# Six PSUM banks in one pool for a state-space scan, with one state sum behind each scan

### What is the reference?

```python
xz = jnp.einsum('bld,ed->ble', hidden_states, in_proj_w)
x, z = jnp.split(xz, 2, axis=-1)
xp = jnp.pad(x, ((0, 0), (K - 1, 0), (0, 0)))
xc = _silu(sum(conv1d_w[:, k] * xp[:, k:k + l, :] for k in range(K)))      # K = 4 taps
dt_r, Bc, Cc = split(xc @ x_proj_w)                                        # 128, N = 16, N = 16
delta = softplus(einsum('blr,dr->bld', dt_r, dt_proj_w) + dt_proj_bias)
def step(h, inp):                                                          # over the 64 positions
    h = h * exp(delta_t[..., None] * A) + (delta_t * x_t)[..., None] * B_t[:, None, :]
    y_t = einsum('bdn,bn->bd', h, C_t)                                     # sum over the 16 states
y = (y + xc * D_param) * _silu(z)
return einsum('bld,ed->ble', y, out_proj_w)
```

### Which lines change?

The pool of banks has six, for turned states, the convolution and the pieces alike; a plan made ahead of time gives each use the bank that is to be left first. TensorE turns all four tiles right behind a step's first piece. ScalarE's scaling for the convolution's last tap is written back to the projection's own bank, and the taps add to it there. VectorE does one sum behind each scan, and the taps stand behind the third scan and its sum. Code for moving sums to other engines, which was switched off (`SHIFTED = ()`), is gone. Cut to its core:

```diff
-BANKS = 2
-TURNED = 3
+BANKS = 6
...
+def order_of(j, m):
+    pieces = [piece for piece in at_step(j, m) if name_and_number(piece)[0] in EMPTIED]
+    return pieces[:1] + list(range(TB)) + pieces[1:]
...
 class Use:
-    def __init__(self, uses, by_act):
-        self.by_act = by_act
-        self.bank = len(uses) % BANKS
-        self.last = uses[-BANKS] if len(uses) >= BANKS else None
-        uses.append(self)
+    def __init__(self, last_of, left):
+        self.bank = min(range(BANKS), key=lambda bank: last_of[bank].left if last_of[bank] else -1)
+        self.last = last_of[self.bank]
+        self.left = left
+        last_of[self.bank] = self
...
+def left_at(step, name, place):
+    if name == "h":
+        return step + 1 + (place + 1) / TB if (step + 1) % NST else step + 1
+    if name == "x":
+        return step + 1.7
+    if name == "turn":
+        return step + (place + 2) / TB
+    if name in EMPTIED_BY_DVE:
+        return step + 1
+    return step + (1.4 if place == 0 else 1.9)
...
-    hT = [ps(f"hT{s}", [P, HT * P]) for s in range(TURNED)]
-    conv_sum = ps("conv_sum", [P, BLK])
     banks = [ps(f"bank{i}", [P, BLK]) for i in range(BANKS)]
...
     def turned_in(j, m, t):
-        return hT[(j * SUMS + TB * m + t) % TURNED]
+        return banks[STATE_USES[j, m, t].bank]
... TensorE
-            def take(at, i=0):
-                use = at.uses[i]
-                if use.last is not None:
-                    pe.wait_ge(act_emptied if use.last.by_act else dve_emptied, use.last.place + 1)
+            def take(use):
+                last = use.last
+                if last is not None and last.kind == "h":
+                    pe.wait_ge(sum_done, last.place)
+                elif last is not None and last.kind == "x":
+                    pe.wait_ge(conv_step, last.summed)
+                elif last is not None:
+                    pe.wait_ge(act_emptied if last.kind == "act" else dve_emptied, last.place + 1)
                 return banks[use.bank]
...
-                    for piece in mine[:1]:
-                        piece_of("body", j, piece)
-                    turn_h(j, m, range(0, TURNED))
-                    for piece in mine[1:]:
-                        piece_of("body", j, piece)
-                    turn_h(j, m, range(TURNED, TB))
+                    for piece in order_of(j, m):
+                        if piece in range(TB):
+                            turn_h(j, m, piece)
+                        else:
+                            piece_of("body", j, piece)
... ScalarE, conv_in
-                if section == "body" or e:
-                    act.wait_ge(conv_step, at.block * ((TAPS - 1) * DT) + (TAPS - 1) * e)
-                nc.scalar.mul(conv_sum[:], banks[at.bank][:], ch[:, e, W0 + TAPS - 1:W0 + TAPS]).then_inc(act_emptied, 1)
+                nc.scalar.mul(banks[at.bank][:], banks[at.bank][:], ch[:, e, W0 + TAPS - 1:W0 + TAPS]).then_inc(act_emptied, 1)
... VectorE
-                part = conv_sum[:].rearrange("p (b l) -> p b l", b=BB)
+                part = banks[at.bank][:].rearrange("p (b l) -> p b l", b=BB)
...
-                        elif i % RING == RING - 1:
-                            for t in range(i - RING + 1, i + 1):
-                                add_state(j, g, n - 1, t)
+                        else:
+                            add_state(j, g, n - 1, i)
+                        if m and i == HT // 2:
+                            for piece in at_step(j, m - 1):
+                                if name_and_number(piece)[0] == "x":
+                                    piece_of("body", j, piece)
...
-                    if m:
-                        for piece in at_step(j, m - 1):
-                            if name_and_number(piece)[0] == "x":
-                                piece_of("body", j, piece)
```

More of the change, by code:

```diff
@@ L93, in at_step, with sums @@
     return [piece for piece in LINE[m] if runs(j, piece)]
-class Use:
-    def __init__(self, uses, by_act):
-        self.by_act = by_act
-        self.bank = len(uses) % BANKS
-        self.last = uses[-BANKS] if len(uses) >= BANKS else None
-        uses.append(self)
+def sums(j, m, t):
+    return (j * STEPS + m) * TB + t + 1
+def order_of(j, m):
+    pieces = [piece for piece in at_step(j, m) if name_and_number(piece)[0] in EMPTIED]
+    return pieces[:1] + list(range(TB)) + pieces[1:]
+class Use:
+    def __init__(self, last_of, left):
[3 more added lines that the diff above has]
+        last_of[self.bank] = self
     def filled(self, full, emptied):
@@ L107, in filled @@
         self.place = emptied
[L110 to L116, removed]
-    full, emptied = 0, {True: 0, False: 0}
[L118 to L134, removed]
+def left_at(step, name, place):
[8 more added lines that the diff above has]
+    return step + (1.4 if place == 0 else 1.9)
@@ new lines, with banks_used @@
+SECTIONS = [("ahead", 0, [(m, AHEAD[m:m + 1]) for m in range(len(AHEAD))])]
+SECTIONS += [("body", j, [(m, order_of(j, m)) for m in range(STEPS)]) for j in range(NBLK)]
+SECTIONS += [("after", NBLK, [(m, AFTER[m:m + 1]) for m in range(len(AFTER))])]
+def banks_used():
+    last_of = [None] * BANKS
+    of, of_state = {}, {}
+    full, emptied = 0, {True: 0, False: 0}
+    for section, j, steps in SECTIONS:
+        for m, todo in steps:
+            step = j * STEPS + m - (len(AHEAD) if section == "ahead" else 0)
+            for place, piece in enumerate(todo):
+                if section == "body" and piece in range(TB):
+                    use = Use(last_of, left_at(step, "h", piece))
+                    use.filled(None, sums(j, m, piece))
+                    use.kind = "h"
+                    of_state[j, m, piece] = use
+                    continue
+                name, i = name_and_number(piece)
+                if name not in EMPTIED:
+                    continue
+                if name in HALVED and i % 2:
+                    uses = of[section, j, piece] = of[section, j, f"{name}{i - 1}"]
+                    uses[0].left = left_at(step, name, place)
+                else:
+                    count = HT if name == "turn" else 1
+                    uses = of[section, j, piece] = [Use(last_of, left_at(step + (name in HALVED), name, d if name == "turn" else place))
+                                                    for d in range(count)]
+                if name in HALVED and i % 2 == 0:
+                    continue
+                by_act = name in EMPTIED_BY_ACT
+                for use in uses:
+                    use.filled(full, emptied[by_act])
+                    use.kind = "x" if name == "x" else "act" if by_act else "dve"
+                    if name == "x":
+                        use.summed = (TAPS - 1) * ((0 if section == "ahead" else j + 1) * DT + i + 1)
+                    full += 1
+                    emptied[by_act] += 1
+    return of, of_state
@@ L137, in step_of @@
 def step_of(piece):
     return next(m for m, pieces in enumerate(LINE) if piece in pieces)
-USES_OF = uses_by_piece()
+USES_OF, STATE_USES = banks_used()
 class Place:
@@ L154, in __init__ @@
             self.full = use.number
-            if use.by_act:
+            if use.kind != "dve":
                 self.act = use.place
@@ L158, in __init__ @@
                 self.dve = use.place
[L161 to L183, removed]
 def turned_bc(block):
@@ L191 @@
 STREAMED = {"x", "z", "out", "xa", "w"}
-STREAM = [(section, j, piece) for section, j, pieces in SECTIONS for piece in pieces
-          if name_and_number(piece)[0] in STREAMED]
+STREAM = [(section, j, piece) for section, j, steps in SECTIONS for _, todo in steps for piece in todo
+          if piece not in range(TB) and name_and_number(piece)[0] in STREAMED]
 TILE_OF = {use: n for n, use in enumerate(STREAM)}
@@ L265, in mamba @@
     xam = x2_sb[:, 1, :]
-    stage = sb("stage", [P, len(SHIFTED), HT * P]) if SHIFTED else None
     ids_i = x2_sb[:, 0, 0:BATCH].bitcast(I32)
@@ L326, in mamba @@
     sum_done = sem("sum_done")
-    scaled = {t: sem(f"scaled{t}") for t in SHIFTED}
-    added = {t: sem(f"state_added{t}") for t in SHIFTED}
     c_copied = sem("c_copied")
@@ L332, in mamba @@
     DBX0, SCAN0 = RING * HT, HT
-    ADDED = 16
     SKIP0, Y0 = 1, HT
@@ L448, in _ @@
         def _(pe):
-            def take(at, i=0):
-                use = at.uses[i]
-                if use.last is not None:
-                    pe.wait_ge(act_emptied if use.last.by_act else dve_emptied, use.last.place + 1)
+            def take(use):
[6 more added lines that the diff above has]
+                    pe.wait_ge(act_emptied if last.kind == "act" else dve_emptied, last.place + 1)
                 return banks[use.bank]
             def cond(at, c):
-                bank = take(at)
+                bank = take(at.uses[0])
                 pe.wait_ge(x_full, at.block * (32 * CONDS) + 32 * (c + 1))
@@ L486, in rank_proj @@
                 if part == 0:
-                    take(at)
```

(37 more changed lines are left out.)

### What did one profiled run look like?

One profiled execution on the slowest core, in us unless ns is written; L12 is line 12 of the kernel. 1 busy time (PEld: TensorE's weight loads), 2 busy tenths in 40 slices (PEclk: granted clock), 3 DMA queues, 4 the chain that ended last, 5 costly groups with the idle time before them and its releaser, 6 DMA issues. The chain is left out here.

```text
span 2016.5 us, 28338 instructions
## 1 busy us (share of the span) xinstructions
PE 1707.2 (85%) x7908; PEld 1247.5 (62%) x7908; DVE 1481.7 (73%) x1981; ACT 804.5 (40%) x1190; POOL 1054.7 (52%) x823
## 2 busy tenths in 40 slices
PE   3857778598788888886867888999979999999998
PEld 2335444464445554445544454777869998999997
DVE  0379999999899999999999950567725566656564
ACT  0456556466566465564564421100012323323222
POOL 0069559787489595697886753000014443434343
PEclk9967988699898789996988879999989999999999
DMA  4212211222113222122222243211216665665664
GB/s 97 70 44 57 71 42 43 69 81 89 63 59 121 61 72 89 58 75 78 63 84 62 85 141 115 67 63 63 86 37 139 159 162 140 154 163 129 163 170 69
DMA packets 131940, 184.19 MB, mean 91 GB/s; under 512 B 23313, under 2 KB 81441, under 8 KB 128609
## 3 DMA queue, kind: packets, MB, share of 16 engines
q1 hardware_dynamic: 109200, 132.52, 20.6%
q0 software_dynamic: 17856, 44.85, 11.5%
q10 hardware_dynamic: 4720, 4.86, 0.9%
HBM read 277.64 MB, written 38.15 MB: 157 GB/s over the span
## 5 line engine op out<-in xcount | busy, mean ns | idle before, releaser
L1093 POOL TENSOR_TENSOR arena_kept<-arena_kept,b_all 128x512 f32<-128x512 f32 x512 | 638.0, 1277 | 251.1 <-DVE arena_kept L980 221.7
L980 DVE TENSOR_TENSOR_SCAN arena_kept<-da,arena_kept 128x512 f32<-128x512 f32 x512 | 597.7, 1205 | 36.8 <-ACT da L834 13.0
L631 PE MATMUL hT<-ident_kept,arena_kept 128*128 128x128 f32 x2048 | 329.7, 310 | 185.6 <-DVE yacc L998 111.9
L834 ACT ACTIVATE da<-arena_kept,a_neg 128x504 f32<-128x504 f32 x512 | 345.8, 684 | 318.4 <-DVE arena_kept L980 314.9
L631 PEld LDWEIGHTS hT<-ident_kept,arena_kept 128*128 128x128 f32 x2048 | 268.1, 159 | 298.7 <-DVE arena_kept L980 230.9
L998 DVE SCALAR_TENSOR_TENSOR yacc<-hT,c_now,yacc 128x512 f32<-128x512 f32 x480 | 333.4, 734 | 19.0 <-PE hT L631 17.9
L1997 POOL DMA_INDIRECT out<-y,slots_kept x76 | 132.1, 1738 | 268.5 <-issue 194.3
L478 PE MATMUL bank<-hid,wt 128*128 128x512 f32 x512 | 253.1, 643 | 6.4 <-ACT conv_sum L684 5.4
L478 PEld LDWEIGHTS bank<-hid,wt 128*128 128x128 f32 x512 | 102.4, 210 | 118.4 <-issue 109.4
L1633 POOL DMA_DIRECT2D slots_kept<-lists_kept x1 | 0.6, 568 | 252.2 <-DVE lists_kept L1583 252.2
L539 PE MATMUL bank<-skip,wt 128*128 128x512 f32 x256 | 126.7, 644 | 2.5 <-DVE skip L929 2.5
(11 more groups left out here) (218 smaller groups left out, 3181.6 us busy)
## 6 DMA issues: line engine op xcount, KB each, us to landing
w_up_kept<-in_up_T SPq DMA_DIRECT2D x76, 1408.0 KB, 6.1
w_dn_kept<-in_dn_T SPq DMA_DIRECT2D x76, 768.0 KB, 7.4
b_all<-bt_scratch SPq DMA_DIRECT2D x128, 256.0 KB, 3.6
wt<-in_in_T SPq DMA_DIRECT2D x64, 256.0 KB, 3.0
wt<-in_out_T SPq DMA_DIRECT2D x32, 256.0 KB, 3.0
x_in<-in_x_pad ACTq DMA_DIRECT2D x16, 256.0 KB
res<-in_x_pad SPq DMA_DIRECT2D x16, 256.0 KB, 4.1
x_scratch<-res SPq DMA_DIRECT2D x16, 256.0 KB, 2.0
```

What stands on the lines that cost most here:

```text
L631: mm = nc.tensor.transpose(turned_in(j, m, t)[:, d * P:(d + 1) * P], h[:, m % RING, d, t * P:(t + 1) * P], ident[:])
L834: nc.scalar.activation(out[:, :, 1:], rows[:, :, 1:], ACT.Exp, scale=a_neg[:, d, n:n + 1]) \
L980: nc.vector.tensor_tensor_scan(h[:, n % RING, i, :], da[i % RING][:], dbx[:, i, :], 0.0, ALU.mult, ALU.add).then_inc(scan_done, 1)
L1093: nc.gpsimd.tensor_tensor(dbx[:, i, :], u[:, d, :], b_all[:, m % RING, :], ALU.mult) \
```

### What were the times without the change?

| | |
|---|---|
| time, median of 3 runs | 2017.18 us (2013.88 to 2018.59) |
| profiled execution | 2018.3 us, span 2016.5 us |
| TensorE matmul, busy | 1707.2 us (85%) |
| VectorE, busy | 1481.7 us (73%) |
| GpSimd, busy | 1054.7 us (52%) |
| ScalarE, busy | 804.5 us (40%) |
| 410 to 690 us: VectorE, TensorE, GpSimd, ScalarE busy | 261.71, 241.33, 204.37, 161.01 of 280 us |

### What was predicted before the run?

VectorE was taken to bound the kernel between the head and the state loop's end; 10 to 12 us from sums, 3 to 4 from the head, perhaps 1 from borders and tail, less some 3, gave -12: 2005 us, range 1985 to 2028.

### What happened to the run time?

New time over old: 1.0428, so slower.

| | before | changed |
|---|---|---|
| time, median of 4 runs | 2016.83 us | 2102.65 us (2102.45 to 2103.4) |
| ratio, 95% interval | | 1.0428 (1.041 to 1.0446) |
| span of the profile | 2016.5 us | 2100.8 us |
| first scan starts, from the timeline | 122.4 us | 177.0 us |
| from the first to the last scan | 1059.5 us | 1094.5 us |

The prediction was 2005 us. Of the 84.3 us by which the span grew, 54.6 lie ahead of the loop over the blocks, where the prediction looked for a small gain; 35.0 lie in the loop, and 5.3 come back behind it.

A forecast was written before the change was run, and what follows sets the result against it.

The forecast's parts named there:

- Ahead of the loop 3 to 4 us are gained: In the head, taps summed in the bank itself spare ScalarE a wait: 0.4 us a tile, eight times, 3 to 4 us.
- VectorE sets the pace in the loop: From head to end of the state loop VectorE paces; the change can only shorten its gaps, 36.8 and 19.0 us.
- The 3 us set aside for new waits: A cost term in the sum, with no place named: new waits cost some 3 us.
- the 7.8 reckoned: Away from borders in the loop, a step's four scans and four sums on VectorE were put at 7.8 us.
- The sums get 10 to 12 of 17.9 us of waiting for TensorE back: In the loop, turning all four tiles at once returns 10 to 12 of 17.9 us that sums wait for TensorE.
- The price is slack: Between a step's last scan and the first sum needing its turned tile: 1.9 us instead of 3.9, or 6.1 with taps.
- TensorE's lateness: TensorE was in projections until 2.7 us after the last scan; the earlier start was expected to remove this.
- The strongest way to the other side: In the loop, lateness stays: 1.3 us stall behind each of 24 tiles, 31 us, about 2045 us; slower overall given 0.23.

### Why was the prediction wrong?

The changed kernel took 2102.65 us against 2016.83. **The main cause lies ahead of the loop: the plan of the banks, whose stand-in of -1 for an unused bank lost against negative planned times, put every piece there into one bank.** With -100 in its place alone the kernel took 2041.14 us: 61.5 of the 86 us. **The second cause is VectorE's order of one sum behind each scan:** with the sums in pairs besides, the kernel took 2006.69 us, 34.5 us less. The taps behind the third scan worked the other way and saved 10 us; with the plan mended and VectorE's old order the kernel took 2016.49 us, no different from before.

- *Ahead of the loop 3 to 4 us are gained, 0.4 us at each of eight convolution tiles, since ScalarE's scaling no longer waits for the tile before.* This is the step that failed most: 54.6 us were lost there. The diff was read as six banks, and the rule that hands them out was not worked through for its first few uses; the -1 stood in the diff, the negative steps in the kernel. TensorE waited 3.6 us for the taps of each tile before starting the next, and its matmuls ran at half pace: eight in 6.6 us where the kernel before took 3.43 a tile. After such a wait TensorE's granted clock was at the lower of its two levels, 0.50 of full speed or 1.2 GHz (58 to 64.5 us), and it was back at 2.4 GHz only near the end of the tile (64.8 to 68 us); from 55 to 131 us its mean was 0.68, against 1.00 from 54 to 84 us before, and 1.00 from 54 to 81 us with -100 in place of -1. The Trainium skill, page TensorE: Matmul & The Clock Gate, section "A second HAM failure mode: psum-queue depth-cycling", tells of a kernel whose TensorE idles briefly between groups as it goes through PSUM banks, and whose clock swings between its two levels; the trace agrees, 0.68 with the gaps and 1.00 without, but here one bank was in use, and most matmuls ran at the lower level. By the last tap of the eighth tile 47.6 us were lost (130.4 us against 82.7), the rest in the pieces behind it, which took the same bank. Nor was the gain there to be had: with six banks in use a tile takes the 3.43 us of TensorE's own matmuls, as before, and the first scan starts at 121.3 us against 122.4.
- *VectorE sets the pace in the loop, and the change can only shorten its gaps.* That VectorE sets the pace was right, "only shorten" was not: VectorE's instructions kept their durations, and its idle time before the scans went from 36.8 to 73.6 us. The 3 us set aside for new waits had no row behind them. A step of four scans and four sums takes 7.1 us and not the 7.8 reckoned, since each starts before the one ahead has ended (pairs of scans at 501.47 and 505.02 us in the kernel before); no term of the sum hung on that.
- *The sums get 10 to 12 of 17.9 us of waiting for TensorE back.* With single sums they got back 4.6 (13.3 left). With pairs, and the plan mended, they got back 17.4 (0.5 left), but most of it turned into other waits: the scans then waited 21.6 us for ScalarE and 16.5 for TensorE, against 13.0 and 4.4 before. VectorE's five main waits, of scans and sums for the other engines, sum to 50.9 us, against 54.2.
- *The price is slack: from the last scan of a step to the first sum that needs its turned tile, 1.9 us instead of 3.9; but the earlier start of the projections removes TensorE's lateness.* The slack was counted rightly and then dismissed: the lateness stayed. At the border of two steps TensorE began to turn 3.58 us after the last scan, with single sums and with pairs alike, and the next scan could start 1.9 us after it, since ScalarE emptied a projection's bank before it made the decay. VectorE lost 2.35 us there with single sums, 1.26 to ScalarE and 1.09 to TensorE, and 0.59 with pairs. So the slack counted toward ScalarE as well, which the prediction left out: with pairs VectorE's scans waited 21.6 us for it, with single sums 36.0. With single sums one scan later, so that two scans again stand ahead of the first sum and two sums behind the last scan, 31 of the 34.5 us came back (2010.19 us), though the waits for ScalarE stayed at 31.7 us. With only the last scan ending one sum earlier, 13.8 did (2027.3 us). TensorE's granted clock in the loop was 0.86 with single sums and 0.88 with pairs; how much of the 34.5 us that is was not tried.
- *The strongest way to the other side: the lateness stays, 1.3 us behind each of 24 convolution tiles, 31 us.* The size is near the 34.5 us measured, but by luck, as the place was wrong. Timed from first scan to first scan, the 24 steps with a convolution tile's taps hold 5.2 of the 35.0 us that the loop took longer with single sums than with pairs; the second halves of the four blocks hold 31.5. Nor are the taps a source of the loss: behind the third scan they save 9.8 us with pairs and 10.1 with single sums. Why they save was not tried by itself. With the taps at the end of the step TensorE's turns waited for taps that still held a bank, 38.8 us in 18 waits with single sums and 42.4 in 22 with pairs, and with the taps behind the third scan, where the plan of banks counts on them, not once; with single sums VectorE's waits for turned tiles at its sums fell from 16.6 to 11.6 us.

The Trainium skill, page Perfetto Trace Analysis, section "Optimization Strategy", says that the same gap repeating on the engine that should be saturated can mean that there isn't room in PSUM for the next tile. The repeated gap of 3.6 us on TensorE ahead of the loop agrees so far: a tile waited for a bank, but only for the one that the plan had given it, and five stood free.

### What carries over to other kernels?

When a plan hands out buffers, write down its first few choices by hand, with the values that stand for "never used": a pool that is used as one buffer looks right in the code and shows in the trace as producer and consumer taking turns. On the engine that sets the pace, order is also slack for the others: put work that needs nothing new right behind the instruction that releases them, and ask for their result as late as the buffers allow. A wait that vanishes from another engine's list (here the 111.9 us that TensorE's turns waited for sums) is no gain until the pacing engine's own idle time falls. And a plan that counts on a place in another engine's order has to move with it.

### What did the runs show of the hardware that was not expected?

VectorE does not mind changing between scans and sums: one of each starts 1.13 + 0.65 = 1.78 us after the last such pair, and two scans with two sums start 3.55 us after the last such four. TensorE's gaps were paid for twice: with a wait of 3.6 us ahead of each tile its granted clock fell to a mean of 0.68, and eight matmuls took 6.6 us against 3.43 without the waits, about as much again.
